# An attention block in 64-step slots: first projections in banks of their own, another place for the maxima, another order of the shared bank's uses

## The chip, the cores and the metric

The kernel runs on one core of one Trainium2 chip. The metric is the device time of one execution in microseconds (us). Engines: PE (TensorE, matrix products; PEld its weight loads), ACT (ScalarE), DVE (VectorE), POOL (GpSimd) and SP (SyncE), which issues every DMA. The kernel before took 1495.97 us, the median of 3 runs (1494.75 to 1496.33).

## The reference

```
x = inputs                                   # [16, 512, 256], f32
q, k, v = x@Wq+bq, x@Wk+bk, x@Wv+bv          # 16 heads of 16
scores  = q.k / sqrt(16) + slope[h] * key    # bias of head and key position
ctx     = softmax(scores) @ v
x = layernorm(x + ctx@Wo + bo)
p = softmax(x @ Wr.T)[:, 7]                  # the last of 8 experts
x = layernorm(x + (gelu(x@W1[7]+b1[7]) @ W2[7] + b2[7]) * p)
```

## The kernel before, in words

Two blocks run one after the other: `attention`, over 16 batches, writes the first layer norm to DRAM; `feed_forward`, which the change does not touch, does the rest. Products are exact by splitting: an f32 operand becomes a high part (a rounded copy) and a low part (the rest), and three products hi*hi, hi*lo, lo*hi are added in PSUM (`three_products`).

**Slots and steps.** The attention block is unrolled in slots s = -2 to 17 of 64 steps u. In slot s the engines work on several batches at once. Step u of slot s does one exponential product of batch s (`scores_for_exp`: one head against 128 keys into one of two banks `ps_exp`), which ACT turns into `probs` (`exponential`). In every fourth step (u % 4 == 1) PE multiplies four finished probabilities with the values into `ps_pv` (`probs_times_values`); after each 16 steps ACT copies `ps_pv` out (`keep_context`, at steps 2, 18, 34 and 50). In every second step, in the kernel before, PE also computes a pair of score products of batch s+1 into one of two double banks `ps_max` (`scores_for_max`, 32 a batch), of which DVE takes row maxima (`row_max`). Exponential and maxima products lie on the two halves of the array's rows. Slots -2 and -1 have no exponentials, slots 15 and later no maxima; slots 16 and 17 only finish batches.

**The shared bank.** Everything else passes through one bank, `ps_side`, one use at a time, at every fourth step (u % 4 == 3) in the order of the table `USES`; `PRESENT` says in which slots a kind is there. A use is filled by PE (`fill`), which waits until the use before has been read (`side_read`), and read by ACT, DVE or both:
- `proj` (four): q and k projections of batch s+2, two halves of channels f; ACT rounds the high part with the bias, DVE computes the low part, SP saves both to DRAM (`save`) and loads them back in the stacked layout of `qs` and `ks` (`load`: 12 DMAs a half).
- `v` (two): the values of batch s+1, read by ACT.
- `nm` (two): the row maxima, transposed; ACT and DVE write minus the maxima in two parts (`m_parts`), four small DMAs put them into rows of `qs` (`maxima`). nm 0 is for the first half of batch s+1, nm 1 for the second half of batch s. The exponential products at step 0 and step 32 wait for these transfers (`m_landed`).
- `ct` (four) and `cb` (two): the context of batch s-1 turned to rows and divided by its sum, then turned back and split.
- `wo` (two): its output projection, to which DVE adds the residual `x_res`.

Kinds in `LATE` (`proj`, `wo`) are read by DVE one step later than others, behind the row maximum of that step. `proj`, `v` and `wo` are long fills (6 or 12 products), the others short (4 transposes).

**Other work placed by step.** `SPLIT_AT`: ACT and DVE split the next turned input (`input_high`, `input_low`). `LN_AT`: DVE's statistics and their aggregates (`statistics`). `NORM_AT`: `normalise`, which waits for POOL's reciprocal root. POOL also adds the output bias to `x_res`. SP issues its transfers in a fixed order in each slot (`slot` under `block.sync`); a wait there holds all later ones.

**The start.** SP loads the first input, the identity, four weights and the biases; DVE splits all four weights before ACT may start (`const_in`, `weight_hi`); slot -2 holds only the four projections of batch 0, each waiting for `ps_side`; slot -1 holds batch 0's values and 32 maxima, and batch 1's projections. In the last slots batch 15's context is turned, projected and normalised with nothing beside it.

In the prediction a cell is four steps, 4k to 4k+3, of a slot.

Of the kernel before, what the change touches and what calls it, by code (L numbers as in the profile page):

```python
# [100 lines left out]
def attention(nc, io, y1, q_parts_dram, k_parts_dram, rows_dram):  # L101
    with ExitStack() as ctx:
# [46 lines left out]
        weight_in = sem("weight_in")  # L149
# [3 lines left out]
        weight_lo = sem("weight_lo")  # L153
        cleared = sem("cleared")
# [43 lines left out]
        def slots(eng, slot):  # L198

            for s in range(FIRST, LAST + 2):  # L200
                slot(s, s % 2)

        def has_a(s):
            return within(s, -2, BATCH - 3)

        def has_m(s):
            return within(s, -1, BATCH - 2)
# [6 lines left out]

        def uses_at(s, u):
            return [(kind, i) for at, kind, i in uses_of(s) if at == u]

        @block.sync
        def _(sync):
            sync.dma_start(xt[:], xt_view[0]).then_inc(x_in, 16)  # L220
            sync.dma_start(ident[:], io["identity"]).then_inc(ident_in, 16)
            for i in range(4):
                sync.dma_start(w_raw[i], weights[i]).then_inc(weight_in, 16)
            for i, n in enumerate("qk"):

                for c in range(CH):
                    sync.dma_start(b_qk[:, i, c:c + 1], io[f"L0_attn_b{n}"][c * P:(c + 1) * P].rearrange("(p a) -> p a", a=1)).then_inc(const_in, 16)
            for c in range(CH):
                sync.dma_start(bv[:, c:c + 1], io["L0_attn_bv"][c * P:(c + 1) * P].rearrange("(p a) -> p a", a=1)).then_inc(const_in, 16)
            sync.dma_start(bo[:], io["L0_attn_bo"].partition_broadcast(P)).then_inc(const_in, 16)  # L230
            sync.dma_start(rows_dram, io["rows"]).then_inc(rows_in, 16)
# [8 lines left out]
            def save(s, f, k):  # L240
                a = s + 2

                wait(sync, landed[f], a * LOADS)
                for dram in ((q_parts_dram, k_parts_dram)[k],):
                    for part in range(2):
                        if part == 0:
                            sync.wait_ge(part_high, a * 4 + 2 * f + k + 1)
                        else:
                            sync.wait_ge(side_read, used(s, "proj", 2 * f + k))
# [24 lines left out]
            def slot(s, e):  # L274
                if has_w(s):

                    if s > 1:
                        sync.wait_ge(side_read, used(s - 1, "wo", 1))
                    sync.dma_start(x_res[:], x_view[s - 1]).then_inc(xres_in, 16)
                if has_m(s):  # L280

                    save(s - 1, 1, 1)
                    wait(sync, exp_full, s * STEPS)
                    load(s + 1, 1 - e, 1)
                if has_w(s - 1):

                    sync.wait_ge(ln_done, s * 2 - 2)
                    sync.dma_start(y_view[s - 2], normed[:]).then_inc(y_saved, 16)
                if has_e(s):
                    maxima(s, e, 1)  # L290
                if has_a(s):
# [3 lines left out]
                    save(s, 0, 0)  # L295
                    save(s, 0, 1)
                if has_m(s):
                    maxima(s, 1 - e, 0)
                if has_a(s):
# [3 lines left out]
                    save(s, 1, 0)  # L303

            slots(sync, slot)
# [3 lines left out]
        def _(pe):  # L309
            pe.wait_ge(ident_in, 16)  # L310
# [33 lines left out]
            def scores_for_max(a, e, n):  # L344
# [4 lines left out]

                wait(pe, max_read, a * 32 + n - 1)  # L350
# [6 lines left out]
            def fill(kind, i, s):  # L357

                wait(pe, side_read, used(s, kind, i) - 1)
                if kind == "proj":  # L360
                    if s == FIRST and i == 0:
                        pe.wait_ge(weight_lo, 4)
# [30 lines left out]

            def values_bias():

                pe.wait_ge(bv_wide, CH)
                pe.wait_ge(weight_in, 16 * 4)
# [4 lines left out]
            def slot(s, e):  # L402
                if s == -1:
                    values_bias()
                    pe.wait_ge(rows_set, 16 * 8)
                if s == 0:
                    pe.wait_ge(bo_ready, 1)
                    pe.wait_ge(cleared, 4)
                for u in range(STEPS):
# [7 lines left out]
                    if u % 2 == 0 and has_m(s):  # L417
                        scores_for_max(s + 1, 1 - e, u // 2)
                    for kind, i in uses_at(s, u):
                        fill(kind, i, s)  # L420

            slots(pe, slot)

        @block.scalar
        def _(act):
            act.wait_ge(const_in, 16 * 7)
            act.wait_ge(weight_hi, 5)
# [16 lines left out]
            def input_high(i, s):  # L444
                if i == 0:
                    act.wait_ge(x_in, s * 16 + 48)

                    if has_m(s):
                        act.wait_ge(side_full, used(s, "v", 1))
                nc.scalar.activation(xt_hi[:, i], xt[:, i], ACT.Copy).then_inc(xt_high, 1)  # L450

# [21 lines left out]
            def slot(s, e):  # L473
                if s == -1:
                    act.wait_ge(cleared, 4)
                for u in range(STEPS):
# [9 lines left out]
                    if u in SPLIT_AT and has_a(s):  # L486
                        input_high(SPLIT_AT[u], s)

            slots(act, slot)

        @block.vector
        def _(dve):
# [6 lines left out]
            dve.wait_ge(weight_in, 16 * 4)  # L499
            for i in range(4):  # L500

                scale = QSCALE if i == 0 else 1.0
                nc.vector.tensor_scalar(w_hi[:, i], w_raw[i], scale, None, ALU.mult).then_inc(weight_hi, 1)
# [3 lines left out]
            dve.wait_ge(const_in, 16 * 7)  # L507
            nc.vector.tensor_scalar(b_qk[:, 0], b_qk[:, 0], QSCALE, None, ALU.mult).then_inc(weight_hi, 1)
            for c in range(CH):
                nc.vector.tensor_copy(bv_cols[:, c], bv[:, c:c + 1].to_broadcast([P, P])).then_inc(bv_wide, 1)  # L510
            dve.wait_ge(weight_hi, 5)
# [7 lines left out]
            def read(kind, i, s, e):  # L519
# [18 lines left out]
                if kind == "wo":  # L538
                    dve.wait_ge(side_full, used(s, kind, i))
                    if i == 0:  # L540
                        dve.wait_ge(xres_ready, s)

                        wait(dve, ln_done, (s - 1) * 2)
# [9 lines left out]
            def input_low(i, s):  # L553
                dve.wait_ge(xt_high, s * 2 + 4 + i + 1)
                nc.vector.tensor_tensor(xt_lo[:, i], xt[:, i], xt_hi[:, i].bitcast(F32), ALU.subtract).then_inc(xt_low, 1)  # L555

            def statistics(i, s):
                w = s - 1
                dve.wait_ge(side_read, used(s, "wo", i))
                for t in (2 * i, 2 * i + 1):  # L560
                    nc.vector.bn_stats(stats[:, t, :], res[:, t, :]).then_inc(ln_stats, 1)
                for t in (2 * i, 2 * i + 1):
# [4 lines left out]
            def normalise(i, s):  # L567
                w = s - 1
# [9 lines left out]
            def slot(s, e):  # L578
                if s == -1:
                    dve.wait_ge(bo_full, 1)  # L580
                    nc.vector.tensor_tensor(bo[:], ps_pv[:, 0:DIM], bo[:], ALU.add).then_inc(bo_ready, 1)
                for u in range(STEPS):
                    if u % 2 == 0 and has_m(s):
                        row_max(s + 1, u // 2)
# [6 lines left out]
                    if u in NORM_AT and has_w(s - 1):  # L591
                        normalise(NORM_AT[u], s - 1)
# [454 lines left out]
```

## Time and profile before

| | us |
|---|---|
| median of 3 runs | 1495.97 |
| the profiled execution | 1505.39 |
| its span, first to last record | 1503.6 |
| PE busy in the span | 1377.8 (92%) |
| DVE busy | 1079.3 (72%) |
| ACT busy | 835.5 (56%) |
| POOL busy | 166.1 (11%) |

The attention block takes the span up to 1073.69 us, where SP issues the second block's first load. Busy shares are means over both blocks and all stages. PEclk is the clock granted to TensorE as a share of its full 2.4 GHz. In a timeline a row is an instruction, or several equal ones in a row (x4), with its start, its duration and, in brackets, the idle time of its engine before it and what ended that. L numbers are lines of the kernel.

### The profile page before, as it was taken

What the parts mean: (1) busy time and instruction counts of PE and PEld (TensorE: products, weight loads), DVE (VectorE), ACT (ScalarE), POOL (GpSimd) and SP (SyncE); (2) the same over time, 40 slices, a digit from 0 to 9 for tenths busy, and PEclk for the clock granted to TensorE, in tenths of its full rate; (3) what the DMA queues carried; (4) which work ended last, traced back from release to release, by engine and by line L of the source; (5) the groups of instructions that cost most, each with busy time, mean ns of one, the idle gap of its engine ahead of it and who ended that gap; (6) DMA issues with size and microseconds to landing.
All of it is one profiled execution on the core that took longest, in us unless ns stands there. A gap on an engine that the chain in (4) does not pass through costs nothing. (4 is left out here: it accounts for less than half of the span.)

```text
span 1503.6 us, 23475 instructions
## 1 busy us (share of the span) xinstructions
PE 1377.8 (92%) x8455; PEld 821.0 (55%) x8455; DVE 1079.3 (72%) x1685; ACT 835.5 (56%) x1490; POOL 166.1 (11%) x151
## 2 busy tenths in 40 slices
PE   3688999999999999999999999988399999999997
PEld 1343443444444444434444444423389999999997
DVE  3678888888888888888888888822356565656565
ACT  1137767767767777676677676755143333433341
POOL 0000000000000000000000000000032222222222
PEclk9569999999999999999999999967599999999999
DMA  6564466555645745666466447000402121212120
GB/s 139 118 113 114 99 115 115 124 109 114 130 91 127 139 101 128 112 113 131 103 116 126 96 114 139 4 30 29 143 17 85 42 84 42 84 42 84 42 84 29
DMA packets 101860, 141.54 MB, mean 94 GB/s; under 512 B 11352, under 2 KB 55912, under 8 KB 101736
## 3 DMA queue, kind: packets, MB, share of 16 engines
q1 hardware_dynamic: 101776, 140.44, 42.5%
q8 instruction: 51, 0.84, 0.2%
q14 instruction: 33, 0.27, 0.1%
HBM read 89.01 MB, written 50.46 MB: 93 GB/s over the span
## 5 line engine op out<-in xcount | busy, mean ns | idle before, releaser
L516 DVE TENSOR_REDUCE mx<-ps_max 128x2 f32<-128x1024 f32 x512 | 617.0, 1219 | 131.6 <-PE ps_max L353 129.7
L435 ACT ACTIVATE probs<-ps_exp 128x512 f32<-128x512 f32 x1024 | 563.4, 595 | 214.0 <-PE ps_exp L330 213.4
L330 PE MATMUL ps_exp<-qs,ks 52*128 52x512 f32 x1024 | 400.5, 468 | 22.0 <-ACT probs L435 21.8
L353 PE MATMUL ps_max<-ks,qs 50*128 50x512 f32 x1024 | 374.4, 466 | 20.4 <-DVE mx L516 11.7
L330 PEld LDWEIGHTS ps_exp<-qs,ks 52*128 52x128 f32 x1024 | 163.4, 188 | 331.5 <-ACT probs L435 294.1
L340 PE MATMUL ps_pv<-probs,vals 128*32 128x512 f32 x2048 | 280.6, 621 | 0.9 <-ACT probs L435 0.9
L871 ACT ACTIVATE act_out<-ps,b 128x512 f32<-128x512 f32 x128 | 88.1, 688 | 182.9 <-PE ps L813 182.0
L353 PEld LDWEIGHTS ps_max<-ks,qs 50*128 50x128 f32 x1024 | 149.4, 192 | 34.1 <-DVE mx L516 21.2
L831 PE MATMUL ps<-w_hi,h_hi 128*128 128x256 f32 x512 | 148.1, 289 | 1.2 <-issue 1.1
L831 PE MATMUL ps<-w_lo,h_hi 128*128 128x256 f32 x512 | 144.3, 282 | 0.0
L831 PE MATMUL ps<-w_hi,h_lo 128*128 128x256 f32 x512 | 144.1, 281 | 0.0
L951 DVE CAST h_hi<-act_out 128x512 fp32r<-128x512 f32 x128 | 57.3, 448 | 117.9 <-ACT act_out L871 117.4
L813 PE MATMUL ps<-yt_hi,w_hi 128*128 128x512 f32 x256 | 105.2, 411 | 6.0 <-DVE yt_lo L939 6.0
L985 POOL TENSOR_TENSOR h_lo<-act_out,h_hi 128x512 fp32r<-128x512 f32 x64 | 82.5, 1290 | 229.6 <-DVE h_hi L951 229.6
L813 PE MATMUL ps<-yt_lo,w_hi 128*128 128x512 f32 x256 | 101.7, 397 | 0.0
L813 PE MATMUL ps<-yt_hi,w_lo 128*128 128x512 f32 x256 | 101.5, 397 | 0.0
L831 PEld LDWEIGHTS ps<-w_hi,h_hi 128*128 128x128 f32 x512 | 96.5, 188 | 3.7 <-issue 1.3
L831 PEld LDWEIGHTS ps<-w_lo,h_hi 128*128 128x128 f32 x512 | 96.6, 189 | 2.0
L831 PEld LDWEIGHTS ps<-w_hi,h_lo 128*128 128x128 f32 x512 | 96.5, 188 | 0.0
L616 POOL TENSOR_SCALAR rstd<-moments 128x4 f32<-128x4 f32 x16 | 3.7, 228 | 837.2 <-DVE moments L565 837.2
L340 PEld LDWEIGHTS ps_pv<-probs,vals 128*32 128x32 f32 x2048 | 40.6, 109 | 84.1 <-issue 82.9
L316 PE MATMUL ps_side<-xt_hi,w_hi 128*128 128x512 f32 x128 | 60.9, 476 | 24.7 <-DVE xt_lo L555 16.7
(98 smaller groups left out, 1749.4 us busy)
## 6 DMA issues: line engine op xcount, KB each, us to landing
qs<-q_parts_dram SPq DMA_DIRECT2D x192, 128.0 KB, 4.2
ks<-k_parts_dram SPq DMA_DIRECT2D x192, 128.0 KB, 6.9
q_parts_dram<-q_parts SPq DMA_DIRECT2D x64, 256.0 KB, 6.6
k_parts_dram<-k_parts SPq DMA_DIRECT2D x64, 256.0 KB, 2.0
rows_to_turn<-attn_out SPq DMA_DIRECT2D x18, 512.0 KB, 4.7
xt<-in_inputs_turned SPq DMA_DIRECT2D x16, 512.0 KB, 4.1
x_res<-in_L_attn_inputs SPq DMA_DIRECT2D x16, 512.0 KB, 3.9
attn_out<-normed SPq DMA_DIRECT2D x16, 512.0 KB, 6.0
```

The lines of the kernel that those rows point to most:

```text
L316: nc.tensor.matmul(out, l_hi, r_hi, start=i == 0, stop=False)
L330: nc.tensor.matmul(ps_exp[u % 2][:], ks[e][low:low + ROWS_EXP, c, kt * P:(kt + 1) * P], qs[e][low:low + ROWS_EXP, c, :], start=True, stop= ...
L340: last = nc.tensor.matmul(ps_pv[32 * j:32 * j + 32, :], vals[e][:, kt, 4 * g + j, :], probs[:, 4 * (tick % 2) + j, :], start=kt == 0, stop ...
L353: last = nc.tensor.matmul(ps_max[n % 2][:, odd, :], qs[e][low:low + ROWS_MAX, c, qt * P:(qt + 1) * P], ks[e][low:low + ROWS_MAX, c, :], st ...
L435: nc.scalar.activation(probs[:, u % 8, :], ps_exp[u % 2][:], ACT.Exp).then_inc(exp_done, 1)
L516: nc.vector.tensor_reduce(mx[:, c // 4, qt, :].rearrange("p (o c) -> p o c", o=2)[:, :, c % 4:c % 4 + 1], ps_max[n % 2][:], AX_X, ALU.max) ...
L616: nc.gpsimd.tensor_scalar(rstd[:].rearrange("p (t a) -> p t a", a=1), moments[:, :, 1:2], EPS, None, ALU.add).then_inc(ln_rstd, 1)
L813: last = nc.tensor.matmul(ps_1[i % 2][:], l[:, c, i * P:(i + 1) * P], r[:, c, :], start=k == 0, stop=k == 5)
L831: last = nc.tensor.matmul(ps_2[t % 2][:, t // 2, :], l[e][:, c, ts], r[:, c, :], start=c == 0 and l is h_hi and r is w2_hi, stop=c == HC - ...
L871: nc.scalar.activation(act_out[:, i % 4, :], ps_1[i % 2][:], ACT.Gelu, bias=b1[:, i:i + 1]).then_inc(f1_act, 1)
L951: nc.vector.tensor_copy(h_hi[1 - e][:, i, :], act_out[:, i % 4, :]).then_inc(h_high, 1)
L985: nc.gpsimd.tensor_tensor(h_lo[1 - e][:, i, :], act_out[:, i % 4, :], h_hi[1 - e][:, i, :].bitcast(F32), ALU.subtract).then_inc(h_low[0], 1)
```

## The change

Slots now run from -1 to 18. The four projections of batch 0 are a part of their own ahead of the slots (`first_projections`): each has a bank of the four of `ps_max`, and batch 0's values use the two `ps_exp`. Weights have a semaphore each and are split in the order of use; the weights of values and output are split by ACT (high) and POOL (low) instead of DVE. SP loads the q weight and the first input first, the identity last.

The maxima of batch s+1 begin at step 20 of slot s and end at step 18 of slot s+1 (`max_at`). `USES` has a new order, in which long and short fills take turns. The output projection of a batch stands one slot later (`wo` at steps 19 and 27 of slot s is that of batch s-2), and with it the statistics, whose aggregates now have places of their own (`means`, `MOMENTS_AT`), and the normalisation. Input splits move from steps 13 and 14 to 15 and 23 (DVE's part to 17 and 25). SP's order in a slot is new: among others the load of half 0 stands behind nm 0's transfers, the load of half 1 behind the save of the last projection, and the residual's load behind the second input.

```diff
-USES = ((3, "v", 0), (7, "ct", 0), (11, "v", 1), (15, "nm", 1), (19, "proj", 0), (23, "ct", 1), (27, "proj", 1), (31, "ct", 2),
-        (35, "nm", 0), (39, "ct", 3), (43, "proj", 2), (47, "cb", 0), (51, "cb", 1), (55, "wo", 0), (59, "wo", 1), (63, "proj", 3))
+MAX_FROM = 20
+USES = ((3, "v", 0), (7, "ct", 0), (11, "v", 1), (15, "ct", 1), (19, "wo", 0), (23, "nm", 1), (27, "wo", 1), (31, "ct", 2),
+        (35, "proj", 0), (39, "ct", 3), (43, "proj", 1), (47, "cb", 0), (51, "proj", 2), (55, "nm", 0), (59, "proj", 3), (63, "cb", 1))
 LATE = ("proj", "wo")
-SPLIT_AT = {13: 0, 14: 1}
-LN_AT = {58: 0, 61: 1}
-NORM_AT = {6: 0, 9: 1}
+HIGH_AT = {15: 0, 23: 1}
+LOW_AT = {17: 0, 25: 1}
+STATS_AT = {33: 0, 49: 1}
+MOMENTS_AT = {41: 0, 57: 1}
+NORM_AT = {1: 0, 9: 1}
-PRESENT = {"proj": (-2, 13), "v": (-1, 14), ("nm", 0): (-1, 14), ("nm", 1): (0, 15),
-           "ct": (1, 16), "cb": (1, 16), "wo": (1, 16)}
-FIRST, LAST = -2, BATCH
+PRESENT = {"proj": (-1, 13), "v": (0, 14), ("nm", 0): (-1, 14), ("nm", 1): (0, 15),
+           "ct": (1, 16), "cb": (1, 16), "wo": (2, 17)}
+FIRST, LAST = -1, BATCH + 2
+def max_at(s, u):
+    a, n = (s + 1, (u - MAX_FROM) // 2) if u >= MAX_FROM else (s, (u + STEPS - MAX_FROM) // 2)
+    return [(a, n)] if u % 2 == 0 and within(a, 0, BATCH - 1) else []
...
             def slot(s, e):                                  # sync
-                if has_w(s):
-                    if s > 1:
-                        sync.wait_ge(side_read, used(s - 1, "wo", 1))
-                    sync.dma_start(x_res[:], x_view[s - 1]).then_inc(xres_in, 16)
-                if has_m(s):
-                    save(s - 1, 1, 1)
+                if within(s, -1, BATCH - 2):
                     wait(sync, exp_full, s * STEPS)
                     load(s + 1, 1 - e, 1)
...
                 if has_e(s):
                     maxima(s, e, 1)
                 if has_a(s):
                     sync.wait_ge(xt_low, s * 2 + 6)
                     if s + 3 < BATCH:
                         sync.dma_start(xt[:], xt_view[s + 3]).then_inc(x_in, 16)
-                    save(s, 0, 0)
-                    save(s, 0, 1)
-                if has_m(s):
+                if has_w(s):
+                    if has_o(s):
+                        sync.wait_ge(side_read, used(s, "wo", 1))
+                    sync.dma_start(x_res[:], x_view[s - 1]).then_inc(xres_in, 16)
+                if has_a(s):
+                    save(s + 2, 0, 0)
+                    save(s + 2, 0, 1)
+                    save(s + 2, 1, 0)
+                if within(s, -1, BATCH - 2):
                     maxima(s, 1 - e, 0)
                 if has_a(s):
                     wait(sync, exp_full, s * STEPS + STEPS // 2)
                     load(s + 2, e, 0)
-                    save(s, 1, 0)
+                    save(s + 2, 1, 1)
+            sync.wait_ge(xt_low, 2)
+            sync.dma_start(xt[:], xt_view[1]).then_inc(x_in, 16)
+            save(0, 0, 0)
+            save(0, 0, 1)
+            load(0, 0, 0)
+            save(0, 1, 0)
+            save(0, 1, 1)
             slots(sync, slot)
...
+            def first_projections():                         # tensor
+                pe.wait_ge(xt_low, 2)
+                for i in range(4):
+                    k, f = i % 2, i // 2
+                    pe.wait_ge(weight_lo, k + 1)
+                    three_products(ps_max[f][:, k, :], [
+                        (w_hi[:, k, c, f * P:(f + 1) * P], w_lo[:, k, c, f * P:(f + 1) * P], xt_hi[:, c], xt_lo[:, c])
+                        for c in range(CH)]).then_inc(first_full, 1)
...
-                    if u % 2 == 0 and has_m(s):
-                        scores_for_max(s + 1, 1 - e, u // 2)
+                    for a, n in max_at(s, u):
+                        scores_for_max(a, a % 2, n)
...
+            input_high(0, 0)                                 # scalar
+            input_high(1, 0)
+            weight_high(2)
+            act.wait_ge(const_in, 16 * 4)
+            act.wait_ge(weight_hi, 3)
+            for i in range(4):
+                first_projection(i)
...
```

## Rows read from the trace of the kernel before

**Rows 1.** Windows by stage: length, busy (instructions) per engine, PEclk, DMA share, GB/s.

```profile
40.87:95.39 54.52, 40.73 (x116) 21.71 (x116) 41.29 (x39) 4.88 (x8) 0.00 (x0) 0.50 0.57 108
95.39:154.55 59.16, 54.05 (x305) 23.65 (x304) 43.20 (x40) 41.37 (x77) 2.37 (x1) 0.93 0.53 108
213.79:273.01 59.22, 56.80 (x361) 26.23 (x360) 50.78 (x65) 42.51 (x80) 3.66 (x4) 1.00 0.59 117
924.60:979.38 54.78, 51.69 (x337) 23.01 (x337) 46.52 (x56) 39.31 (x75) 3.40 (x2) 1.00 0.27 58
979.38:1044.28 64.90, 58.13 (x245) 20.82 (x245) 11.40 (x30) 38.34 (x72) 4.54 (x5) 0.71 0.06 20
1044.28:1073.69 29.41, 13.58 (x56) 9.71 (x56) 10.38 (x28) 1.79 (x3) 3.97 (x4) 0.53 0.14 49
```

**Rows 2.** Timeline of TensorE, slot 2: start, duration, operation [idle before <-releaser].

```profile
232.64 0.50 PE L330 MATMUL ps_exp<-qs,ks 52*128 52x512 f32 x1
...
235.35 0.65 PE L378 MATMUL ps_side<-ident,ctx_t 128*128 128x128 f32 x4 [0.31 <-DVE q_parts L523]
235.94 0.50 PE L330 MATMUL ps_exp<-qs,ks 52*128 52x512 f32 x1
...
236.28 0.40 PE L330 MATMUL ps_exp<-qs,ks 52*128 52x512 f32 x1
...
238.27 0.50 PE L316 MATMUL ps_side<-xt_hi,w_hi 128*128 128x512 f32 x1
...
239.86 0.50 PE L330 MATMUL ps_exp<-qs,ks 52*128 52x512 f32 x1
...
246.02 0.50 PE L330 MATMUL ps_exp<-qs,ks 52*128 52x512 f32 x1
...
246.99 0.50 PE L330 MATMUL ps_exp<-qs,ks 52*128 52x512 f32 x1 [0.24 <-ACT probs L435]
```

**Rows 3.** Timeline of VectorE, the same slot.

```profile
234.55 0.74 DVE L523 SCALAR_TENSOR_TENSOR q_parts<-ps_side,b_qk,q_parts 128x512 fp32r<-128x512 f32 x1
```

**Rows 4.** Timeline of ScalarE, the same slot.

```profile
245.85 0.59 ACT L442 ACTIVATE ctx_t<-ps_pv 128x512 f32<-128x512 f32 x1
```

**Rows 5.** Timeline of all engines at the start.

```profile
12.77 1.28 ACT L450 ACT_TABLE_LOAD   x1 [12.77 <-DVE b_qk L508]
...
16.24 0.76 PE L316 MATMUL ps_side<-xt_hi,w_hi 128*128 128x512 f32 x1 [16.24 <-DVE xt_lo L555]
...
19.18 0.69 ACT L458 ACTIVATE q_parts<-ps_side,b_qk 128x512 fp32r<-128x512 f32 x1 [3.96 <-PE ps_side L318]
19.89 1.11 SPq L250 DMA_DIRECT2D q_parts_dram<-q_parts  x2
...
27.57 0.80 SPq L260 DMA_DIRECT2D qs<-q_parts_dram  x2
```

**Rows 6.** The page's DMA issues: transfer, queue, count, KB each, median us to landing.

```profile
k_parts_dram<-k_parts SPq DMA_DIRECT2D x64, 256.0 KB, 2.0
...
xt<-in_inputs_turned SPq DMA_DIRECT2D x16, 512.0 KB, 4.1
```

**Rows 7.** Timeline of TensorE in slot -1.

```profile
60.74 1.22 PE L353 MATMUL ps_max<-ks,qs 50*128 50x512 f32 x4
```

**Rows 8.** Timeline of TensorE in slot 15.

```profile
1004.13 0.99 PE L330 MATMUL ps_exp<-qs,ks 52*128 52x512 f32 x2
...
1008.39 1.28 PE L330 MATMUL ps_exp<-qs,ks 52*128 52x512 f32 x2 [0.69 <-ACT probs L435]
```

**Rows 9.** Timeline of TensorE and VectorE in the tail.

```profile
1058.88 0.58 PE L316 MATMUL ps_side<-w_hi,ct_hi 128*128 128x256 f32 x1 [1.41 <-DVE ct_lo L537]
...
1062.57 0.75 DVE L561 BATCH_NORM_STATS2 stats<-res 128x6 f32<-128x256 f32 x2
...
1062.59 0.58 PE L316 MATMUL ps_side<-w_hi,ct_hi 128*128 128x256 f32 x1 [0.78 <-DVE res L544]
```

**Rows 10.** Timeline of SP's queue in slot 2.

```profile
248.11 2.44 SPq L271 DMA_DIRECT2D qs<-m_parts  x4
```

More of the change, by code:

```diff
@@ L198, in slots @@
         def slots(eng, slot):
-            for s in range(FIRST, LAST + 2):
+            for s in range(FIRST, LAST + 1):
                 slot(s, s % 2)
         def has_a(s):
-            return within(s, -2, BATCH - 3)
-        def has_m(s):
-            return within(s, -1, BATCH - 2)
+            return within(s, -1, BATCH - 3)
         def has_e(s):
@@ L219, in _ @@
         def _(sync):
+            sync.dma_start(w_raw[0], weights[0]).then_inc(weight_in[0], 16)
             sync.dma_start(xt[:], xt_view[0]).then_inc(x_in, 16)
-            sync.dma_start(ident[:], io["identity"]).then_inc(ident_in, 16)
-            for i in range(4):
-                sync.dma_start(w_raw[i], weights[i]).then_inc(weight_in, 16)
+            sync.dma_start(w_raw[1], weights[1]).then_inc(weight_in[1], 16)
             for i, n in enumerate("qk"):
@@ L506, in _, with first_projection @@
                                                op0=ALU.mult, op1=ALU.subtract).then_inc(weight_lo, 1)
[L507 to L511, printed above, removed]
+            def first_projection(i):
+                k, f = i % 2, i // 2
+                dve.wait_ge(part_high, i + 1)
+                nc.vector.scalar_tensor_tensor(out=parts[k][:, 1, f, :], in0=ps_max[f][:, k, :], scalar=b_qk[:, k, f:f + 1],
+                                               in1=parts[k][:, 0, f, :].bitcast(F32), op0=ALU.add, op1=ALU.subtract).then_inc(first_read, 1)
             def row_max(a, n):
@@ L578, in slot @@
             def slot(s, e):
-                if s == -1:
-                    dve.wait_ge(bo_full, 1)
-                    nc.vector.tensor_tensor(bo[:], ps_pv[:, 0:DIM], bo[:], ALU.add).then_inc(bo_ready, 1)
                 for u in range(STEPS):
-                    if u % 2 == 0 and has_m(s):
-                        row_max(s + 1, u // 2)
+                    for a, n in max_at(s, u):
+                        row_max(a, n)
                     for kind, i in uses_at(s, u - 1) if u else uses_at(s - 1, STEPS - 1):
@@ L590, in slot @@
                             read(kind, i, s, e)
-                    if u in NORM_AT and has_w(s - 1):
-                        normalise(NORM_AT[u], s - 1)
-                    if u - 1 in SPLIT_AT and has_a(s):
-                        input_low(SPLIT_AT[u - 1], s)
-                    if u in LN_AT and has_w(s):
-                        statistics(LN_AT[u], s)
+                    if u in NORM_AT and has_o(s - 1):
+                        normalise(NORM_AT[u], s - 3)
+                    if u in LOW_AT and has_a(s):
+                        input_low(LOW_AT[u], s + 2)
+                    if u in STATS_AT and has_o(s):
+                        statistics(STATS_AT[u], s)
+                    if u in MOMENTS_AT and has_o(s):
+                        means(MOMENTS_AT[u], s - 2)
+            weight(0)
+            input_low(0, 0)
+            input_low(1, 0)
+            weight(1)
+            dve.wait_ge(const_in, 16 * 4)
+            nc.vector.tensor_scalar(b_qk[:, 0], b_qk[:, 0], QSCALE, None, ALU.mult).then_inc(weight_hi, 1)
+            dve.wait_ge(weight_hi, 3)
+            for i in range(4):
+                first_projection(i)
+            dve.wait_ge(bias_in, 16 * 3)
+            for c in range(CH):
+                nc.vector.tensor_copy(bv_cols[:, c], bv[:, c:c + 1].to_broadcast([P, P])).then_inc(bv_wide, 1)
+            dve.wait_ge(bo_full, 1)
+            nc.vector.tensor_tensor(bo[:], ps_pv[:, 0:DIM], bo[:], ALU.add).then_inc(bo_ready, 1)
             slots(dve, slot)
```

130 lines of the change are left out of this document (82 added, 48 removed).

## The prediction

> **What bounds the kernel now.** I read the windows by stage first, then TensorE's timeline inside one inner slot, then ScalarE's and VectorE's rows beside its gaps, then the start and the tail. The windows [rows 1] show four regions ahead of the second block: a start of 40.87 us up to the first maxima; slot -1 of 54.52 us, all of it at a granted clock of 0.50; inner slots of 59.22 us at 1.00 (slot 0 has 59.16 at a mean of 0.93); a long slot 15 (64.90 us at 0.71) and a tail of 29.41. In an inner slot TensorE's rows cover 56.80 of 59.22 us, VectorE's 50.78 and ScalarE's 42.51: TensorE is the path, and what can be won there is its gaps.
>
> Cut the slot at every fourth exponential product (a cell: steps 4k to 4k+3, the bank use last). A long cell runs 235.94 to 239.86, 3.92 us, its use starting 2.33 us in (238.27). The short cell before it runs 232.64 to 235.94, 3.30 us; its use starts at 235.35, 2.71 us in, held by VectorE's late read of q_parts [rows 2], which began only at 234.55, behind a row maximum [rows 3]. So a short cell is 2.92 us plus 0.38 where the use ahead is read late. The other gap is ScalarE's: at 246.02 a cell begins and its second exponential product comes at 246.99, 0.97 later, where the normal distance is 0.34 (235.94 to 236.28) [rows 2]. ScalarE had put a context copy (245.85) between two exponentials of a short cell [rows 4]. With the wait it passes on this costs about 0.7.
>
> In the slot shown, six uses follow a late-read one (6 x 0.38 = 2.3 us), three cells follow a short cell with extra ScalarE work (3 x 0.7 = 2.1; the third extra work is the two input splits at steps 13 and 14) and two lose some 0.15: 4.7 in all, 54.5 of pure work.
>
> **The change, part by part.**
>
> Start. The table load at 12.77 stood behind all weights and biases; the first product came at 16.24, 3.47 us later, its read at 19.18, the save at 19.89, the load could start at 27.57, and the first maxima stood 13.30 behind that, at 40.87 [rows 1, 5]. Now ScalarE waits for the turned input alone, second in SP's queue: issue near 1.2 plus its median landing of 4.1 [rows 6] is 5.3, first product 8.8, that is 7.4 earlier. The four products no longer wait for one bank, but the first save decides. It now stands directly behind the second input load on SP and in the queue, where it had 3.8 us of distance, so I take 0.5 off: 34.0, **-6.9**. Ends: a save landing in 2.0 us like k's median [rows 6] instead of the 7.68 from 19.89 to 27.57 gives -13; if small transfers in front eat everything, 0. Two value products and the bias product follow while the load lands, and cost nothing; uncovered they would take some 6 us (two products of 2.94 each).
>
> Slot -1. From step 20 to the end it took 60.74 to 95.39 before [rows 1, 7], 34.65 us: 22 maxima, three projections, one use of negated maxima. The new slot -1 is those 22 maxima with four projections. A projection at this clock is 2.94 (16.24 to 19.18) [rows 5], so 37.6 for 54.52: **-16.9**. Ends: -20 were the clock full in part of it, -13 if the second half's loads come late.
>
> Slot 0 has the same uses and as many maxima as before: **0**. A mean clock of 0.93 over 59.16 us is 8 us at half clock; without them -4, twice as many +4.
>
> Inner slots, twelve (2 to 13). The products are the same 54.5. Projections and output sums are still read a step late: six times 0.38 stay, each now ahead of a short use. The context copies stand at steps 2, 18, 34 and 50, all now in cells with a long use, where ScalarE has a microsecond to spare: their 2 x 0.7 go. The input splits move to 15 and 23. The first lies between cells and delays the next cell's second exponential by some 0.15; the second follows the negated-maxima read in a short cell, and both delay the next exponential by about a microsecond, of which a long cell swallows all but 0.35. Two short cells behind a value use keep 0.15 each. Sum 54.5 + 2.3 + 0.15 + 0.35 + 0.3 = 57.6, **-1.6 a slot, -19.2**. VectorE gets its extra reads beside two maxima in each cell; it has 8 us free in a slot (50.78 of 59.22) and no cell now takes two extra passes together with a short use, so I charge nothing. Ends: 0 (every removed gap comes back elsewhere) to -2.6 (the splits cost nothing, the late reads half): 0 to -31.
>
> Slot 1 loses both output uses to slot 2: two long cells become empty at about 3.0 (a little over the short cell), two late reads go: 57.6 - 1.8 - 0.8 = 55.0 for the 59.2 of every inner slot, **-4.2** (-3 to -5). Slot 14 keeps its outputs; without projections, as before, 54.78 becomes 53.6, **-1.2** (0 to -2).
>
> Slot 15 gains ten maxima in its first 20 steps; they sit beside the exponentials, as in every slot. Mean clock 0.71 over 64.90 us [rows 1] is 38 us at half clock, where an empty cell costs 4.26 (1004.13 to 1008.39) [rows 8] against 3.0: about 11 us lost. The maxima keep TensorE dense for a third of the slot longer; I expect some 7 lost: **-4**. Ends -11 (never slow) and +3 (slow to the end). The Trainium skill ("TensorE: Matmul & The Clock Gate", "HAM oscillation") says that gaps in which TensorE waits bring it back to half rate; by it alone the last two thirds of the slot stay exposed and the sum would take the +3 end. The row's half clock agrees that it drops, not how soon.
>
> Tail. The output of batch 14 now stands in slot 16, between context uses of one bank with nothing beside it: 1058.88 to 1062.59 is 3.71 a use [rows 9], two make 7.4. The statistics of the first half were covered by the second output's products (1062.57 beside 1062.59); now they come after both: 0.75 and the aggregate, 1.1. GpSimd's residual add and batch 14's normalisation lie beside the remaining transposes. **+8.5** (6 to 10).
>
> Sum: -6.9 - 16.9 + 0 - 4.2 - 19.2 - 1.2 - 4 + 8.5 = **-43.9**. The profiled execution took 1505.39 us (span 1503.6, 1.8 around it): 1461.5. The runs' median is 1495.97, 0.994 of it: **1452**.
>
> The added tightness. Negated maxima go out at steps 23 and 55 for exponentials at steps 32 and 64: 9 steps, where 17 and 29 were given. From the start of the cell behind the use, 7.4 us remain (a long cell and a short one with late read). SP's first issue came 248.11 - 246.02 = 2.1 in, of which 0.65 was ScalarE's gap: 1.45; four issues take 2.44 [rows 10], and a landing like k's 2.0 makes 5.9. 1.5 to spare, so nothing is charged. SP is free then: the load of half 0 has moved behind the second group, the store and the load of half 1 ahead of the first.
>
> **Rivals.**
> *Maxima rows land late (slower).* Behind the waiting product stands all of TensorE's queue, and ScalarE and VectorE starve with it. Loads and saves now bunch: two loads, saves and the store, 4.2 MB, are issued between step 58 and the next slot's step 10. At 117 GB/s and a share of 0.59 [rows 1] the engines carry 198 when busy: 21 us for the 26 there are. If loads alone run slower, the four small transfers queue behind them. At 31 places (step 32 of 16 slots, step 0 of 15) the win is gone when each is 1.4 us late, that is landing 5 us after issue instead of 2; with the 7.7 of the first save [rows 5] it is about 4 late, +124: 1575. Half a microsecond to one late gives 1467 to 1483. For: the median landings lie between 2.0 and 4.1. Against: no product in the inner slots waits for a DMA now. The Trainium skill ("DMA: Bandwidth & Descriptors", "Queues, rings and completion order") says that each DMA engine takes its ring in order, which is this rival's mechanism; no row shows these landings. Late but still a win 12%, slower 5%.
> *The alternation buys nothing.* The late reads are the larger share and stay; new splits could cost what the copies did. Inner slots stay at 59.2: +22 (slots 1 to 14), 1474. For: TensorE is covered 96% of the slot. Against: rows 4 names the copy. 15%.
> *More.* Full clock earlier in slot -1, 0 or 15, or a save that lands sooner: 1437. 8%.
>
> **How the numbers follow.** Forecast 60%, its own range 1442 to 1464. To hold 8 in 10 the range reaches to the second and third rivals: 1437 to 1480. Above lie late rows of over a microsecond. Differences of 0.2%, 3 us, are what a measurement can tell: faster 0.94, same 0.01, slower 0.05.
>
> **What would show it.** First maxima at 34 and slot 0 at 72 us; inner slots of 57.6 with no context copy ahead of a delayed exponential, but six waits for q_parts, k_parts and res per slot; granted clock of 0.5 through slot -1; 8 us more between the last exponential and the second block. A wait of an exponential product for the transfer into qs, at steps 0 or 32, would prove me wrong, as would an inner slot at or above 59.

## Result and the profile after

The changed kernel took 1456.41 us (median of 4 runs, 1454.54 to 1461.42), the kernel before 1495.36 beside it (1494.36 to 1496.33): a ratio of 0.9745, 95% interval 0.9719 to 0.977. The forecast was 1452, range 1437 to 1480. The profiled execution after took 1454.54 us, span 1452.8.

Windows of the changed kernel (columns as in [rows 1]): start, slot -1, slots 0, 1 and 3, slot 14, slot 15, tail, second block.

```profile
0.00:37.97 37.97, 11.48 (x52) 9.51 (x53) 12.59 (x19) 8.69 (x13) 3.22 (x7) 0.80 0.79 157
37.97:73.72 35.75, 26.51 (x72) 13.23 (x73) 26.53 (x26) 3.34 (x5) 0.00 (x0) 0.55 0.56 120
73.72:131.27 57.55, 51.86 (x307) 22.92 (x305) 44.95 (x43) 41.12 (x77) 0.00 (x0) 0.97 0.46 108
131.27:187.13 55.86, 53.71 (x337) 23.84 (x338) 46.12 (x50) 42.57 (x80) 2.38 (x1) 1.00 0.55 116
244.52:301.89 57.37, 55.64 (x361) 25.88 (x360) 50.24 (x65) 42.84 (x80) 3.66 (x3) 1.00 0.56 121
875.72:929.60 53.88, 51.08 (x339) 22.68 (x338) 46.30 (x59) 39.04 (x74) 3.63 (x3) 1.00 0.45 82
929.60:989.56 59.96, 54.30 (x265) 20.66 (x264) 21.32 (x36) 38.35 (x73) 3.61 (x3) 0.79 0.06 19
989.56:1023.15 33.59, 15.38 (x80) 11.11 (x80) 15.18 (x43) 2.30 (x4) 4.83 (x5) 0.75 0.19 63
1023.15:1452.80 429.65, 409.71 (x2691) 373.45 (x2691) 255.29 (x645) 151.95 (x209) 107.57 (x98) 0.98 0.20 67
```

Against [rows 1], stage by stage in the two profiled executions (slots 2 to 13 are the 688.59 us from 187.13 to 875.72; before, the 710.81 from 213.79 to 924.60):

| stage | before | after | forecast of the change | measured |
|---|---|---|---|---|
| start | 40.87 | 37.97 | -6.9 | -2.9 |
| slot -1 | 54.52 | 35.75 | -16.9 | -18.8 |
| slot 0 | 59.16 | 57.55 | 0 | -1.6 |
| slot 1 | 59.24 | 55.86 | -4.2 | -3.4 |
| slots 2 to 13, each | 59.23 | 57.38 | -1.6 | -1.85 (-22.2 in all) |
| slot 14 | 54.78 | 53.88 | -1.2 | -0.9 |
| slot 15 | 64.90 | 59.96 | -4 | -4.9 |
| tail | 29.41 | 33.59 | +8.5 | +4.2 |
| second block | 429.9 | 429.65 | 0 | -0.3 |

Inside slot 3, TensorE's timeline shows what stayed: the late read, now ahead of a short use (the counterpart of [rows 2]).

```profile
277.03 0.50 PE L357 MATMUL ps_exp<-qs,ks 52*128 52x512 f32 x1
...
277.37 0.40 PE L357 MATMUL ps_exp<-qs,ks 52*128 52x512 f32 x1
...
279.73 0.66 PE L405 MATMUL ps_side<-ident,ctx_t 128*128 128x128 f32 x4 [0.30 <-DVE q_parts L591]
280.32 0.50 PE L357 MATMUL ps_exp<-qs,ks 52*128 52x512 f32 x1
```

The short cell is 277.03 to 280.32, 3.29 us, with its 0.30 of wait; its second exponential product comes 0.34 behind the first. ScalarE's timeline has the context copy of [rows 4] now at 247.22, in a cell whose use is long, and the next cell (248.43) starts its second product 0.34 later (248.77), where before it was 0.97 [rows 2].

```profile
247.22 0.59 ACT L485 ACTIVATE ctx_t<-ps_pv 128x512 f32<-128x512 f32 x1
```

```profile
248.43 0.50 PE L357 MATMUL ps_exp<-qs,ks 52*128 52x512 f32 x1
...
248.77 0.40 PE L357 MATMUL ps_exp<-qs,ks 52*128 52x512 f32 x1
```

The start, SP's queue (the counterpart of [rows 5]), and under it the windows in which the save is awaited:

```profile
10.50 0.35 SPq L257 DMA_DIRECT2D ks<-rows_dram  x1
10.89 0.41 SPq L327 DMA_DIRECT2D xt<-in_inputs_turned  x1
11.66 1.20 SPq L270 DMA_DIRECT2D q_parts_dram<-q_parts  x2
13.69 1.11 SPq L270 DMA_DIRECT2D k_parts_dram<-k_parts  x2
24.52 2.68 SPq L280 DMA_DIRECT2D qs<-q_parts_dram  x6
```

```profile
18.00:20.00 2.00, 1.37 (x9) 0.92 (x7) 0.42 (x1) 1.12 (x2) 0.26 (x1) 1.00 1.00 378
20.00:22.00 2.00, 0.00 (x0) 0.00 (x0) 0.00 (x0) 0.00 (x0) 1.00 (x1) 1.00 0.16 56
22.00:24.00 2.00, 0.00 (x0) 0.00 (x0) 0.09 (x1) 0.75 (x2) 0.00 (x0) 0.62 0.13 51
```

The first products and reads came sooner than forecast (7.89 for 8.8), but the save of q, issued at 11.66, let the load go only at 24.52: 12.9 us, where [rows 5] has 7.7. And for its last 4 us only some two of sixteen DMA engines were busy (shares 0.16 and 0.13).

### The profile page after: what moved, and what is told of

The parts are those of the page before. It is cut to its first block and busy times, and to the rows that moved or that the text cites. A ratio compares the mean times of both kernels' runs of the same rounds, so it can differ in the third digit from the quotient of the medians.

```text
span 1452.8 us, 23473 instructions
## 1 busy us (share of the span) xinstructions
PE 1341.7 (92%) x8455; PEld 808.3 (56%) x8455; DVE 1070.0 (74%) x1681; ACT 841.6 (58%) x1492; POOL 169.0 (12%) x153
## 5 line engine op out<-in xcount | busy, mean ns | idle before, releaser
L357 PE MATMUL ps_exp<-qs,ks 52*128 52x512 f32 x1024 | 392.0, 460 | 12.7 <-ACT probs L478 12.5
L693 POOL TENSOR_TENSOR x_res<-x_res,bo 128x1024 f32<-128x1024 f32 x16 | 38.0, 2376 | 674.3 <-DMA x_res<-in_L_attn_inputs 674.3
L343 PE MATMUL ps_side<-xt_hi,w_hi 128*128 128x512 f32 x120 | 55.7, 464 | 0.2 <-DVE m_parts L618 0.2
```

The lines of the kernel that those rows point to most:

```text
L343: nc.tensor.matmul(out, l_hi, r_hi, start=i == 0, stop=False)
L357: nc.tensor.matmul(ps_exp[u % 2][:], ks[e][low:low + ROWS_EXP, c, kt * P:(kt + 1) * P], qs[e][low:low + ROWS_EXP, c, :], start=True, stop= ...
L693: nc.gpsimd.tensor_tensor(x_res[:], x_res[:], bo[:].rearrange("p (a d) -> p a d", a=1).to_broadcast([P, TILES, DIM]), ALU.add).then_inc(xr ...
```

## Experiments

Slot times below are from the starts of the exponential products of step 0.

**The start: what held the save.** Three edits, each in a kernel of its own. *Rows split* (each of the eight row transfers becomes two):

```diff
+for h in range(2):
+    sync.dma_start(qs[i][row:row + 2, h:PAIRS:2]..., rows_dram[2:4, odd, h:PAIRS:2])
+    sync.dma_start(ks[i][row:row + 4, h:PAIRS:2]..., rows_dram[:, odd, h:PAIRS:2])
```

> The eight transfers of bias rows into qs and ks each become two (even and odd pairs), so that they need not be so few and so large. In the changed kernel the first save of q was issued at 11.66 us and load(0,0,0) came out only at 24.52, while DMA share stood at 0.13 to 0.16 from 20 to 24 us. Theory A (a few engines are still busy with the rows, and the save's share on them waits behind): the save lands 5 us or less after its issue, the load starts near 19 and the first maxima come at 32 +- 2 instead of 37.97. Theory B (the second input load, issued directly ahead of the save, holds it): nothing moves, first maxima at 37 to 40. Nothing else of the kernel should move by more than 0.5 us apart from the clock.

*Input behind* (the second input load moves from ahead of the saves to behind `load(0, 0, 0)`):

> The second input load is issued behind the first load of the stacks instead of ahead of the first save. Theory B (that load held the save): the save lands in about 7.5 us as in the kernel before, or sooner, and the first maxima come near 33. Theory A (the rows' few engines held it): first maxima stay at 37 to 38, the load still comes out at 24 to 25. In both, slot -1's first projection may wait for its input: the input splits at steps 15 to 25 of slot -1 have some 8 us to spare, so 0 to +1 there.

*Rows apart*:

```diff
-...                     # the eight row transfers, ahead of the input load
+def set_rows(i): ...    # the four of stack pair i
 ...
 save(0, 0, 1)
+set_rows(0)
 load(0, 0, 0)
+set_rows(1)
```

> The bias rows of the first stack pair are issued behind the two first saves, those of the second pair behind the first load, so that no row transfer stands ahead of a save; the second input load stays directly ahead of the save. So far: splitting each row transfer brought the load's issue from 24.52 to 23.51 us, moving the second input load behind brought it to 20.62, and in all three kernels the DMA share stood at 0.1 to 0.2 for 4 to 6 us ahead of the load's issue, also without the input load there. Theory A (that low stretch is the rows' last pieces on one or two engines, and the saves' shares behind them): it is gone ahead of the load, which is issued at 16 to 18, first maxima at 30 to 33. Theory B (the rows have no part in it): load at 23 or later, first maxima at 37 or later. A third outcome, load early but first maxima still near 37, would say that the rows now hold the load's own pieces as they held the save's.

Measured: rows split, load issued at 23.51, first maxima at 36.33 (1456.01 us); input behind, 20.62 and 34.48 (1451.29); rows apart, 15.90 and 32.86 (1454.40). One run each; the changed kernel's start stands as it is in five of the other experiments, with loads at 24.18 to 25.95 and first maxima at 38.06 to 39.96. Theory A's numbers held only in the third, and the first two refuted A and B as they were put: each took a part. A's first test was a weak one: split rows still go to the same two or four partitions. And the third edit moves more than the rows: with none of them to issue, SP sends the second input load at 7.88 instead of 10.89, so it is no longer directly ahead of the save. SP's queue now shows no wait for the save:

```profile
7.88 0.43 SPq L327 DMA_DIRECT2D xt<-in_inputs_turned  x1
11.49 1.20 SPq L270 DMA_DIRECT2D q_parts_dram<-q_parts  x2
13.47 1.11 SPq L270 DMA_DIRECT2D k_parts_dram<-k_parts  x2
...
15.90 2.66 SPq L280 DMA_DIRECT2D qs<-q_parts_dram  x6
```

The DMA issues from 11 to 15 us, with the median time to landing, of the changed kernel and of rows apart:

```profile
q_parts_dram<-q_parts SPq DMA_DIRECT2D x2, 256.0 KB, 9.7
```

```profile
q_parts_dram<-q_parts SPq DMA_DIRECT2D x2, 256.0 KB, 2.0
```

What held the save, the traces tell by the updates of the semaphores that count landings: q's save, two transfers, has 32. In the changed kernel 28 of them came by 20.04 and the last four at 22.90 to 24.50, behind the last landing of the rows at 22.04. In the kernel before it was the same: 28 by 23.11, the rows' last at 25.25, the last four at 26.86 to 27.55. With the input behind, the rows ended at 19.36 and the save at 20.60; with rows apart all 32 had come by 14.38, 2.9 us after the issue. So where rows stand ahead, the save ends 1.2 to 2.6 us behind their last landing, in both kernels; and without the input load there the rows themselves ended sooner, for a reason not shown.

The load itself then took 17.0 us to the first maxima instead of 13.5, so 8.6 us gained at the save became 5.1. The Trainium skill ("DMA: Bandwidth & Descriptors", "Queues, rings and completion order") has each DMA engine take its ring in order; that the save landed late behind the rows and not when ahead of them (12.9 and 2.9 us) agrees. The time, 1454.40, hid the gain: in this execution the tail ran at a granted clock of 0.50 and took 38.53 us for 33.59.

**The turn of long and short.**

```diff
-(31, "ct", 2), (35, "proj", 0), ... (47, "cb", 0), (51, "proj", 2),
+(31, "proj", 0), (35, "ct", 2), ... (47, "proj", 2), (51, "cb", 0),
```

> The order of uses in the middle of the slot becomes long-long-short-short instead of in turn (proj0 at step 31 and ct2 at 35, proj2 at 47 and cb0 at 51), so that the context copies at steps 34 and 50 stand in cells with a short use again. Everything is computed as before. Theory (the copies' place beside long uses is what the inner slots won): two copies again cost about 0.7 each, less what two late-read pairs change (a long cell behind a long cell loses nothing at the bank): about +1.0 us a slot, inner slots near 58.4 for 57.4, some +13 us in all, 1469. Rival (the turn of long and short is indifferent, the gain came from elsewhere): inner slots 57.4 +- 0.2 and the time within 3 us of 1456.

**Late reads.**

```diff
-LATE = ("proj", "wo")
+LATE = ()
```

> Projections and outputs are read by VectorE in the step of the use, no longer one step later. Theory (the late reads are the 0.38 us by which six short cells of a slot exceed 2.92): short cells behind a projection or an output come to 2.9 to 3.0, an inner slot to 55.3 to 55.9 instead of 57.4, and the time to 1429 to 1436 (-20 to -27 us). Rival (the read then stands on VectorE ahead of the next row maximum and waits there for ScalarE's half of the read, so the maxima run late and TensorE waits for their bank): short cells 2.9 but long cells longer, an inner slot at 57.4 or above, the time at 1456 or up to 1475.

Medians over slots 2 to 13, cells 7 to 15 (l marks a long use; the kernel before has other uses in these cells):

```
cell              7      8      9      10     11     12     13     14     15    slot
before           3.30    2.87   3.64 l 4.09   3.29   2.92 l 4.61 l 4.22 l 4.24   59.21
changed          3.23  l 3.92  3.29  l 3.92  3.30  l 3.92  3.24  l 3.91  3.29   57.38
pairs          l 4.24    3.30  3.20  l 4.10 l 4.30   3.29  3.15  l 4.15  3.28   58.36
read at once     2.94  l 4.07  2.92  l 4.10  2.92  l 4.10  2.87  l 4.15  2.95   56.37
```

*Pairs*: 0.98 a slot, as expected, but not from the copies alone. A short cell behind a use read at once is 2.92; with the copy ahead of it, 3.20 and 3.15: 0.25 a copy, not the 0.7 of the kernel before (cell 9: 3.64). But here a late read holds the copy's own cell, and with the next one it takes what the two took before (cells 8 and 9: 3.30 + 3.20, and 2.87 + 3.64), so the late read's wait covers part of the copy. The four late reads' waits cost what they did (1.46 for 1.38), only that two now fall on long cells (4.24 and 4.30 for 3.92). The rest is long behind a short use that is read at once (4.10 and 4.15 for 3.92). The timeline has the copy's trace, 0.52 for 0.34 to the second product:

```profile
281.03 0.50 PE L357 MATMUL ps_exp<-qs,ks 52*128 52x512 f32 x1
281.03 0.73 PE L382 MATMUL ps_max<-ks,qs 50*128 50x512 f32 x2
281.55 0.49 PE L357 MATMUL ps_exp<-qs,ks 52*128 52x512 f32 x1
```

The timed median, 1464.67 (1456.66 to 1468.7; ratio to before 0.9764, interval 0.9717 to 0.981), doesn't part from the changed kernel's 0.9745; twelve slots that agree within 0.06 do.

*Read at once*: 1446.12 us, ratio 0.9645 (0.961 to 0.968), faster, but 1.0 a slot for the 1.5 to 2.1 expected. Six short cells lose 0.29 to 0.38 each, and the long cells behind them gain 0.15 to 0.24. TensorE and ScalarE there:

```profile
278.25 0.66 PE L405 MATMUL ps_side<-ident,ctx_t 128*128 128x128 f32 x4
278.84 0.50 PE L357 MATMUL ps_exp<-qs,ks 52*128 52x512 f32 x1
...
279.26 0.49 PE L357 MATMUL ps_exp<-qs,ks 52*128 52x512 f32 x1
```

```profile
278.12 1.09 ACT L478 ACTIVATE probs<-ps_exp 128x512 f32<-128x512 f32 x2 [0.44 <-PE ps_exp L357]
```

The second product now comes 0.42 behind the first instead of 0.34, when ScalarE has done the short cell's last exponential (278.12 + 1.09 = 279.21); by its use the cell is 0.17 behind, and what adds the rest is not shown. So half of what a late read's removal saves is lost again in the next cell.

**The half clock at both ends.** Products that nothing reads, 80 of them ahead of the first maxima, two behind each maxima pair of slot -1, and a score pair at every even step of slot 15 from 22 on:

```diff
+for _ in range(80):
+    idle_product()      # w_hi into ps_pv, 512 columns
...
+if s == BATCH - 1 and u >= 22 and u % 2 == 0:
+    ...                 # scores of pair 7 into ps_max[u // 2 % 2]
```

> Products that nothing reads are added where TensorE ran at half clock: 80 of 512 columns between the bias product and the first maxima, two behind each pair of maxima in slot -1, and from step 22 of slot 15 a pair of score products at every even step into the banks of the maxima. The output is unchanged. Theory (the granted clock follows how densely TensorE is fed, and the half clock is what slot -1, the last two thirds of slot 15 and the tail pay): slot -1 at a clock of 0.9 or more and 30 to 32 us instead of 35.75; slot 15 at 1.00 and 50 to 53 instead of 59.96; the tail 29 to 33 instead of 33.59; in all -13 to -17, some 1441. Rival (slot -1 and the tail are paced by VectorE's reads and not by the clock, or the clock does not follow such products): slot -1 at 36 to 46, since 44 products more at half clock cost up to 19 us of TensorE's time, slot 15 at 59 or more.

Measured: 1440.82. Its windows of slots -1 and 0, and of slot 15 up to 975:

```profile
38.26:69.77 31.51, 30.49 (x117) 15.40 (x116) 27.91 (x27) 3.34 (x5) 0.00 (x0) 1.00 0.62 128
```

```profile
69.77:124.52 54.75, 50.25 (x305) 21.62 (x305) 43.58 (x42) 40.89 (x77) 0.00 (x0) 1.00 0.62 112
923.27:975.00 51.73, 47.88 (x303) 19.92 (x302) 21.33 (x36) 37.10 (x71) 3.62 (x3) 1.00 0.07 22
```

The clock is at full throughout: slot -1 lost 4.2 us, slot 0, whose clock I had not counted on, 2.8, slot 15 some 7. The rival is out. Of slot 15's gain a part can belong to the execution: without such products it took 53.72 to 61.70 in the experiments, where slot 0 was never under 57.5.

**Rows late** (the prediction's slower rival, brought about).

```diff
-maxima(s, e, 1)         # ahead of the input load
 ...
 sync.dma_start(x_res[:], x_view[s - 1]).then_inc(xres_in, 16)
+maxima(s, e, 1)
```

> SP issues the second group of negated maxima (needed at step 32) behind the next input load and the residual load, which waits for the second output's read, instead of ahead of both; nothing else moves. This makes the slower rival of the prediction happen on purpose. In the changed kernel the four issues end at 269.5 in slot 3 and the product at step 32 comes at 273.11 without a wait. They would now end near 275.4. Theory (about 1.5 us to spare, landing 2 us): step 32 comes 4 to 6 us late in each of 14 slots, with a wait for the transfer into qs in TensorE's rows, +60 to +85 us, 1515 to 1540. Rival (landing is under a microsecond and more is to spare): under +3 a slot, below 1500. If instead two 512 KB loads ahead in the queue hold the small rows: 8 or more a slot, above 1570.

Measured: 1559.42, slots 2 to 14 at 61.5 to 64.5. SP's queue and TensorE at step 32 of slot 3:

```profile
289.93 2.43 SPq L291 DMA_DIRECT2D qs<-m_parts  x4
```

```profile
294.20 0.54 PE L357 MATMUL ps_exp<-qs,ks 52*128 52x512 f32 x1 [4.00 <-DMA qs<-m_parts]
...
296.97 0.79 PE L357 MATMUL ps_exp<-qs,ks 52*128 52x512 f32 x1
297.56 0.56 PE L357 MATMUL ps_exp<-qs,ks 52*128 52x512 f32 x1
```

The wait is the theory's (3.8 to 4.2 us in slots 2 to 14), the price is not: 6.4 a slot, and the time lies above the theory's 1540 and below the third case's 1570. After the wait the products come 0.59 apart instead of 0.34 for some microseconds (clock 0.94 over the half slot). Behind the two loads the rows landed 1.84 us after the last issue (292.36 to 294.20). In the changed kernel they land sooner: its trace has their last landing update in slot 3 at 270.78, 1.3 us after the issues end (269.49), for a product at 273.11. So 2.3 us are to spare at step 32, and by the same updates some 2.0 at step 0 in slots 2 to 13.

**The phase of the maxima** (`MAX_FROM = 12`).

> The maxima start at step 12 of the slot before instead of step 20; everything else is as in the changed kernel. Theory (the phase only moves work between the ends): slot -1 gets four maxima more at half clock, 1.6 us each, 42 instead of 35.75; slot 15 keeps eight steps fewer beside maxima, 1 to 2 us longer; inner slots 57.4 as before; +7 to +9 in all, some 1464. Rival (the later start is what lets the loads land, which are issued from 51 us of the slot before on and stand in a queue busy until 20 us of the slot): inner slots 3 to 6 us longer, with a wait of the first maxima product for the transfer into ks or qs at step 12, +45 to +90.

Measured: 1459.92; slot -1 40.87, slots 1 to 12 within 0.1 of the changed kernel's, slot 15 61.70 for 59.96, no wait for the loads. The phase only moves work between the ends. The time is 3.5 us above the changed kernel's and not 7 to 9, in one run whose tail took 31.53 us (clock 0.82) for 33.59.

**All together.**

> All that helped, in one kernel: late reads made in their own step, bias rows behind the first saves (stack 0) and the first load (stack 1), the second input load behind the first load, and the products that nothing reads (48 instead of 80 ahead of the first maxima, since these come sooner). Theory (each works in its own stage, so their stage times add): first maxima 30.5, slot -1 31.5, slot 0 53.8, slot 1 55.0, slots 2 to 13 56.4 each, slot 14 53.8, slot 15 with the tail 85.9, second block 429.65: 1417 +- 4, 39 below the changed kernel. Rival (they share the slack that each took: the added products end behind the earlier load, or the earlier start lets the loads of half 1 land late): first maxima at 34 or slot -1 at 35, 1424 or more.

> The same with one pair of score products, which nothing reads, behind each bank use of the tail (slots 16 and 17). Theory (in the tail half of what a use costs is the clock: 2.4 at full, 3.66 at half): the tail's eight uses keep the clock up and cost 0.5 to 1.2 less each, 4 to 7 us less than the kernel without them, 1412. Rival (the clock falls all the same in a tail that mostly waits for VectorE, and a pair at half clock then stands 0.4 ahead of the next use): the same to 3 us slower, 1417 to 1420.

Measured: 1431.46 (1430.84 to 1434.4), and with the filled tail 1429.64 (1428.87 to 1430.84). Both missed by 14 and 18, at the place that the rival named: first maxima at 34.78 and slot -1 at 38.84. Windows of the first:

```profile
18.00:31.00 13.00, 12.48 (x57) 9.84 (x55) 0.42 (x1) 1.12 (x2) 1.30 (x1) 1.00 1.07 125
31.00:34.78 3.78, 0.05 (x1) 0.03 (x1) 0.00 (x0) 0.00 (x0) 0.00 (x0) 0.78 1.06 277
34.78:50.00 15.22, 15.22 (x33) 6.93 (x34) 10.91 (x10) 1.15 (x2) 0.00 (x0) 0.50 0.67 124
```

```profile
34.78 0.79 PE L387 MATMUL ps_max<-ks,qs 50*128 50x512 f32 x2 [3.73 <-DMA ks<-k_parts_dram]
```

The 48 products ended at 31.05, TensorE waited 3.73 us for the load, and then ran slot -1's added products at 0.50. The filled tail brought 1.8 us, not 4 to 7, and the intervals of the two ratios to the kernel before overlap (0.9529 to 0.9569, 0.9519 to 0.9559); in the two profiles it took 31.10 us (clock 0.87) for 36.38 (0.57), but the kernel without it was profiled in its longest run (1434.4), and an unfilled tail took 31.53 in the run with the phase moved. What filling the tail is worth is not shown. So, with 62 products and the input load back ahead of the saves:

> As the kernel with all that helped and the filled tail, but with 62 instead of 48 products ahead of the first maxima and the second input load again ahead of the first save, as in the run with the rows apart alone (first maxima 32.86). Theory (the 3.7 us in which TensorE waited behind the last such product for the load brought it to half clock, and slot -1 with its added products paid for that; the input load beside the load of the stacks took the start's gain): first maxima at 33.0 to 34.2 with under 0.5 us of wait, slot -1 at clock 0.95 or more and 31.5 us, slot 0 at 66 instead of 73.4, 1422 +- 3. Rival (the half clock of slot -1 comes from its own gaps, not from the wait ahead): slot -1 again at 38 to 39, 1428.

Measured: 1422.76 (1422.51 to 1422.94), ratio to before 0.9502, interval 0.9484 to 0.952; the changed kernel's was 0.9745. Its start and slot -1:

```profile
0.00:33.52 33.52, 25.28 (x115) 20.69 (x115) 13.09 (x19) 8.57 (x13) 2.89 (x7) 1.00 0.85 187
33.52:65.36 31.84, 30.47 (x117) 15.48 (x116) 27.52 (x27) 3.34 (x5) 0.00 (x0) 1.00 0.61 128
```

Slot -1 with the same added products ran at 1.00 once no wait stood ahead of it: the wait was the cause, and not slot -1's own gaps. Which of the two edits took it away was not tried apart. This version beats both kernels.

## Why the prediction was right, and where it wasn't

*Right, from the chain of gaps.* The inner slots and slot -1 carry the gain, 41 of 50.8 us in the profiles; the forecast had 36 of 43.9. Long cells of 3.92, short ones of 2.92 plus the late wait: both are in the cells after. Slot 14 came within 0.3. Slot 1 won 3.4 and not 4.2, since its copy of step 18 now stands in a cell without a use and the next one takes 3.59 for 2.92, where the forecast had the late read's wait gone.

*Right by its terms.* By cells an inner slot is now 54.7 of work, 2.0 of late reads and 0.65 of the rest, where the forecast had 54.5, 2.3 and 0.8. The copies' 0.7 each is what they cost in short cells in the kernel before (cell 9), and behind their new places no cell pays it. The 0.25 of the run with pairs is no other price, since a late read's wait covers part of the copy there; and a long use behind a short one that is read at once costs 0.2, which the forecast did not have at those places. Nor is 0.38 what taking a late read away is worth: half of it returns in the next cell.

*The start: mis-sized, -6.9 for -2.9.* The step that failed is the save's landing. The prediction took the 7.7 us of [rows 5] as the save's own and added half a microsecond for its new place. They were the end of the rows: in both kernels the save landed 2.3 to 2.5 us behind the rows' last landing, and SP had issued the last row only 2.8 us earlier, at 10.50 for 13.34, which is the 2.9 that the start won. So a save issued 8.2 us sooner took 12.9.

```profile
13.34 0.26 SPq L238 DMA_DIRECT2D ks<-rows_dram  x1
```

With no rows ahead the save took 2.9, with the second input load 3.6 us ahead of it (rows apart) or behind it (all together). That a row of the same operation existed was no bound on it: in both kernels other transfers ahead in the queue set it.

*The tail: mis-sized, +8.5 for +4.2.* The work was right, its clock not. The same tail took 38.53 or 38.54 us in five of the experiments (clock 0.50), which is +9.1, and 33.59 in the changed kernel at 0.75, where an output use fell from 3.66 us (995.21 to 998.87) to 2.42 (998.87 to 1001.29):

```profile
995.21 0.53 PE L343 MATMUL ps_side<-w_hi,ct_hi 128*128 128x256 f32 x1 [0.81 <-DVE ctx_tok L599]
...
998.87 0.39 PE L343 MATMUL ps_side<-w_hi,ct_hi 128*128 128x256 f32 x1 [0.78 <-DVE res L612]
...
1001.29 0.66 PE L405 MATMUL ps_side<-ident,ctx_t 128*128 128x128 f32 x4 [0.79 <-DVE res L612]
```

*Slot 15*, -4 for -4.9, lies inside what it can be: 53.72 (clock 0.95, the run with pairs) to 61.58 (0.75, read at once) with the same work in it. The Trainium skill ("TensorE: Matmul & The Clock Gate", "HAM oscillation") says that gaps in which TensorE waits bring the half rate, and the prediction weighed that at +3; these rows and the 3.73 us ahead of the 0.50 above agree that gaps do, not that they must in every execution.

*The time is closer than its parts.* The sum fell 7.0 short of the profiles' change; scaling it by 0.994 took 9.5 us off, while the changed kernel's median in fact stands 1.9 above its profile. The two errors cancelled but for 4.4 us, and so did those of the start (4.0) and the tail (4.3): that is luck. The profile of before lay high by its clock: 0.949 over the span, where runs of the same kernel at 0.968 or 0.969 took 1492 to 1493. A factor between two executions of one kernel is no property that a change keeps.

*The slower rival* failed on its mechanism as priced: 2.3 us to spare (1.5 forecast), since the rows land 1.3 us after the last issue and not 2.0, and no wait at steps 0 or 32. Its price would have been more than forecast, 6.4 for a wait of 4. Two of its readings were off. Landings "between 2.0 and 4.1" are the two rows shown; the same list of the kernel before also has these:

```profile
ks<-k_parts_dram SPq DMA_DIRECT2D x192, 128.0 KB, 6.9
q_parts_dram<-q_parts SPq DMA_DIRECT2D x64, 256.0 KB, 6.6
```

And from step 58 to the maxima at step 20 are 26 steps, which at 0.9 us a step is 23.4 us and not 26. *The alternation buys nothing* failed by 0.98 a slot.

## What to carry to other kernels

Where one engine is the path, cut its time at a repeating instruction and compare cells: what a gap is worth shows only with the cell behind it, for a wait removed can be cover for another engine. A transfer's landing time belongs to its place in the queue; before it is carried to another kernel, find what stood ahead of it and when that landed. And price a stretch that runs at a varying clock at both levels, and keep both as the term's ends.

## What the runs showed of the hardware

- Eight row transfers (384 KB in all, into 2 or 4 partitions each) ahead of a save left the DMA share at 0.13 to 0.16 for the last 4 us of its landing, 12.9 us; 28 of its 32 landing updates had come 4.5 us before the last. Issued ahead of the rows it landed in 2.9.
- A wait of 4.0 us in each slot cost 6.4: the products after it ran at 0.59 us apart for 0.34, and the granted clock of the half slot behind it was 0.94 for 1.00.
- Products that nothing reads, put where TensorE waited or ran sparsely, held the granted clock at 1.00 and made slot -1 4.2 us, slot 0 2.8 and slot 15 some 7 us shorter (an execution without them came within 0.9 of the last), though they added work; where they ended 3.7 us too early, slot -1 was 3.1 longer than the changed kernel's 35.75.
